# A new order of the stages in the two windowed-attention layers of a three-part transformer block

**Profiler page.** The page is one execution under the profiler, slowest core; times in us unless marked ns, Lnnn a source line. Parts: engine busy times, 40 slices in busy tenths (PEclk is TensorE's granted clock), DMA queues, the critical chain, the costliest instruction groups (busy, mean ns, idle before and its releaser), DMA issues.

```text
span 2194.3 us, 44849 instructions
## 1 busy us (share of the span) xinstructions
PE 2084.9 (95%) x13992; PEld 1478.4 (67%) x13992; DVE 1660.9 (76%) x3987; ACT 1484.5 (68%) x3418; POOL 1345.4 (61%) x1376
## 2 busy tenths in 40 slices
PE   3899999999999999978999999999989999999998
PEld 2444444444444444337898888788878888887887
DVE  4777788788888888548888888566388888876775
ACT  2288777788888888755777777554367777775443
POOL 0344565533444444377898887455379988875775
PEclk7699999999999999899999999999999999999999
DMA  7667777677667667325554545200065545451211
GB/s 162 107 127 152 147 147 138 143 151 152 148 147 160 158 149 151 116 90 137 120 122 106 117 106 132 76 20 6 4 146 110 123 106 119 105 125 49 63 58 44
DMA packets 201338, 248.92 MB, mean 113 GB/s; under 512 B 26584, under 2 KB 119512, under 8 KB 201112
## 3 DMA queue, kind: packets, MB, share of 16 engines
q1 hardware_dynamic: 198552, 237.68, 49.4%
q0 software_dynamic: 2560, 8.39, 1.0%
HBM read 97.47 MB, written 63.44 MB: 73 GB/s over the span
## 4 chain that ended last, share of the span: by engine, by line
PE 83%; DMA 4%; POOL 4%; DVE 3%; SPq 2%; ACT 2%; issue 2%; POOLq 0%; ACTq 0%; DVEq 0%
PE PS L495 14%; PE PS L497 13%; PE PS L496 13%; PE PS L616 10%; PE PS L600 9%; PE PS L583 5%; PE PS L685 5%; PE PS L709 5%; PE PS L694 4%; PE PS L669 2%; DMA QS<-NM 2%; DMA hs<-HL 1%; SPq L1476 1%; SPq L1508 1%; POOL TM L1266 1%
## 5 line engine op out<-in xcount | busy, mean ns | idle before, releaser
L1013 DVE TENSOR_REDUCE MX<-PS 128x1 f32<-128x512 f32 x1024 | 640.1, 682 | 166.1 <-PE PS L583 157.9
L837 ACT ACTIVATE PT<-PS 128x512 f32<-128x512 f32 x1024 | 551.2, 604 | 128.3 <-PE PS L600 124.0
L600 PE MATMUL PS<-QS,KS 50*128 50x512 f32 x1024 | 385.9, 459 | 17.5 <-DMA QS<-NM 11.9
L583 PE MATMUL PS<-KS,QS 48*128 48x512 f32 x1024 | 350.6, 448 | 27.7 <-DMA KS<-hs 24.6
L600 PEld LDWEIGHTS PS<-QS,KS 50*128 50x128 f32 x1024 | 165.7, 187 | 288.8 <-issue 200.2
L1381 POOL TENSOR_TENSOR PB<-PB,RC 128x512 f32<-128x512 f32 (+1 forms) x256 | 273.4, 1078 | 54.7 <-DVE RC L1135 54.7
L616 PE MATMUL PS<-PT,VP 128*17 128x512 f32 x2048 | 273.8, 607 | 1.3 <-ACT OT L844 0.6
L900 ACT ACTIVATE PB<-PB,NMf 128x256 f32<-128x256 f32 (+1 forms) x512 | 245.4, 490 | 12.6 <-DVE NMf L1126 12.3
L583 PEld LDWEIGHTS PS<-KS,QS 48*128 48x128 f32 x1024 | 171.9, 189 | 85.0 <-issue 47.4
L1126 DVE CUSTOM_DVE_ANT_0 PB<-PS,mk 128x256 f32<-128x256 f32 (+1 forms) x512 | 178.3, 386 | 57.8 <-PE PS L685 51.7
L1361 POOL TENSOR_TENSOR RI<-RI,mhalf 128x8 f32<-128x8 f32 x128 | 213.3, 1666 | 10.7
(11 more groups left out here) (182 smaller groups left out, 5060.2 us busy)
## 6 DMA issues: line engine op xcount, KB each, us to landing
qT<-QN SPq DMA_DIRECT2D x384, 128.0 KB, 2.3
hs<-HL SPq DMA_DIRECT2D x64, 512.0 KB, 4.1
kT<-kT SPq DMA_DIRECT2D x256, 128.0 KB, 2.5
QS<-hs SPq DMA_DIRECT2D x192, 128.0 KB, 4.9
KS<-hs SPq DMA_DIRECT2D x192, 128.0 KB, 7.6
od<-OT SPq DMA_DIRECT2D x64, 256.0 KB, 5.0
OC<-od SPq DMA_DIRECT2D x32, 256.0 KB
cst<-rs SPq DMA_DIRECT2D x32, 256.0 KB
```

Source lines behind the costliest of these rows:

```text
L583: pe.matmul(PS[:, bank, :], QS[rows, s, h // 2, qt * P:(qt + 1) * P], KS[rows, s, h // 2, :], start=True, stop=True).then_inc(fills("amax" ...
L600: pe.matmul(PS[:, bank, :], KS[rows, s, pair, kt * P:(kt + 1) * P], QS[rows, s, pair, :], start=True, stop=True).then_inc(fills("score", v ...
L837: act.activation(PT[:, kt % 2, 2 * i + half], PS[:, TURNS["score", vb, g, kt, half, i][0], :], ACT.Exp).then_inc(drains("score", vb, g, kt ...
L1013: dve.tensor_reduce(MX[:, vb % 2, h // 8, qt, c:c + 1], PS[:, TURNS["amax", vb, h, qt][0], :], AX, ALU.max).then_inc(drains("amax", vb, h, ...
```

**Old kernel.**

- time, median of 3 runs: 2196.5 us (2194.31 to 2196.94)
- profiled execution: its own time, span: 2196.5 us, 2194.3 us
- busy over the span: TensorE 95%, VectorE 76%, ScalarE 68%, GpSimd 61%
- chain that ended last: TensorE 83%, DMA 4%, GpSimd 4%, VectorE 3%
- 0 to 1110 us (first two sub-layers and the start of the third): TensorE busy 1038.12, granted clock 0.95
- 1250 to 1350 us (inside the first windowed layer): TensorE busy 100.00, VectorE 86.15, ScalarE 73.75, GpSimd 84.65, granted clock 1.00
- 1350 to 1450 us (layer's end, MLP begins): TensorE busy 92.48
- 1550 to 1600 us (MLP's end, second layer begins): TensorE busy 42.93
- 1750 to 1850 us (inside the second windowed layer): TensorE busy 99.65, VectorE 86.91, GpSimd 85.62
- 1950 to 2050 us (second layer's end): TensorE busy 92.12

**Reference program.**

```python
x = _layernorm(x + _L0_attn_ref(x, w_qkv, w_proj))               # 16 heads, full attention
x = _layernorm(x + _L0_xattn_ref(x, ctx_1024, ctx_1024, ...))    # 16 heads, cross attention
x = _layernorm(x + _L0_ffn_ref(x, ...))
...
def _layer(x, wqkv, qs, ksc, wo, lg, lb, w1, b1, w2, b2):        # twice in _L0_ffn_ref
    h = shift_token(x)
    q, k, v = jnp.split(h @ wqkv, 3, axis=-1)                    # 8 heads of 64
    q = l2norm(q) * qs
    k = l2norm(k) * ksc
    q, k = rotary_xpos(q, k)
    o = local_attention(q, k, v)     # window of 128, looks at itself and the one before
    x = x + o @ wo
    h = shift_token(x)
    ...                              # layer norm, gated MLP
    return x + h @ w2 + b2
```

**Change tried.**

`WINDOW_ORDER` gets another order, and some entries another step offset `k`. The entries are the same 63, and so are the functions that they call. On TensorE one step was

wval, wpt 0, wout, wqk 0, wscore 0, wqkt 0, wscore 1, wpt 1, wpt 2, wscore 2, wqkt 1, wscore 3, wpt 3, wtr, wpv 0, wpv 1, wqk 1

and becomes

wval, wpt 0, wpt 1, wout, wqk 0, wscore 0, wqkt 0, wscore 1, wqkt 1, wpv 0, wpt 2, wpt 3, wscore 2, wtr, wqk 1, wscore 3, wpv 1.

The queues of the other engines and the DMA issues are reordered too. Some other stages are placed by their index in this list (`place`), and so fall beside other entries.

```diff
--- before.py
+++ after.py
@@ -160,14 +160,13 @@
 
 
 WINDOW_ORDER = (
-    ("wval", None, -1), ("wpt", 0, 1), ("wscale", 2, 1), ("wout", None, 2), ("wqk", 0, -2), ("wscore", 0, 0), ("wqn", 1, -1), ("wqkh", 0, -1),
-    ("wqkt", 0, -1), ("wrecip", 1, 1), ("wswap", (0, 0), -1), ("wres", None, 2), ("wadd", 1, -1), ("wscore", 1, 0), ("wsq", 0, -2), ("wptc", 1, 1),
-    ("wmax", 0, 0), ("wpt", 1, 1), ("wexp", 0, 0), ("wscale", 3, 1), ("wswap", (0, 1), -1), ("wmax", 1, 0), ("wqkl", 0, -1), ("wqkh", 1, -1),
-    ("wptc", 2, 1), ("wptc", 3, 1), ("wswap", (1, 0), -1), ("wpt", 2, 1), ("wswap", (1, 1), -1), ("wsum", 0, -2), ("wmax", 2, 0), ("wqkl", 1, -1),
-    ("chore_lo", None, 0), ("wexp", 1, 0), ("wrot", 0, -2), ("wrn", 0, -2), ("wscore", 2, 0), ("wscale", 0, 0), ("wscale", 1, 0), ("wqn", 0, -2),
-    ("wqkt", 1, -1), ("wscore", 3, 0), ("wpt", 3, 1), ("wrecip", 0, 0), ("wadd", 0, -2), ("woh", None, 1), ("chore", None, -1), ("wol", None, 1),
-    ("wtr", None, -2), ("wtrl", None, -2), ("wtrh", None, -2), ("wsq", 1, -2), ("wpv", 0, 1), ("wexp", 2, 0), ("wv", None, -2), ("wsum", 1, -2),
-    ("wexp", 3, 0), ("wrn", 1, -2), ("wmax", 3, 0), ("wpv", 1, 1), ("wrot", 1, -2), ("wqk", 1, -2), ("wptc", 0, 0),
+    ("wsum", 1, -1), ("wval", None, -1), ("wpt", 0, 1), ("wrot", 1, -1), ("woh", None, 2), ("wpt", 1, 1), ("wout", None, 2), ("wres", None, 2),
+    ("wqk", 0, -2), ("wadd", 1, -1), ("wexp", 2, 1), ("wrn", 0, -2), ("wrecip", 1, 1), ("wv", None, -1), ("wmax", 0, 0), ("wexp", 3, 1),
+    ("wscale", 0, 0), ("wscale", 1, 0), ("wptc", 0, 1), ("wptc", 1, 1), ("wsum", 0, -2), ("wqn", 0, -2), ("chore", None, -1),
+    ("wsq", 0, -2), ("wqkh", 0, -1), ("wswap", (0, 0), -1), ("wscore", 0, 0), ("wqkl", 0, -1), ("wswap", (0, 1), -1), ("wrn", 1, -2), ("wexp", 0, 0), ("wqkt", 0, -1), ("wqkh", 1, -1), ("wswap", (1, 0), -1),
+    ("wptc", 2, 1), ("wmax", 1, 0), ("wqkl", 1, -1), ("wswap", (1, 1), -1), ("wscore", 1, 0), ("wrot", 0, -2), ("wrecip", 0, 0), ("wqkt", 1, -1),
+    ("wexp", 1, 0), ("wptc", 3, 1), ("wadd", 0, -2), ("wpv", 0, 1), ("wpt", 2, 1), ("wmax", 2, 0), ("wpt", 3, 1), ("wqn", 1, -2),
+    ("wscale", 2, 0), ("wscale", 3, 0), ("wsq", 1, -2), ("chore_lo", None, 1), ("wscore", 2, 0), ("wtr", None, -2), ("wtrl", None, -2), ("wtrh", None, -2), ("wmax", 3, 0), ("wol", None, 1), ("wqk", 1, -2), ("wscore", 3, 0), ("wpv", 1, 1),
 )
```

**After the run.** Slower: a run takes 0.92% more time than it did.

| | before | changed |
|---|---|---|
| median time | 2196.7 us (2194.3 to 2203.7) | 2221.2 us (2211.7 to 2229.7) |
| ratio, 95% interval | | 1.0092 (1.0063 to 1.0120), slower |
| profiled span | 2194.3 us | 2218.3 us |

A forecast was written before the change was run, and what follows sets the result against it. TensorE, never idle in the windowed layers' steady state, was taken as the bound. To 2196.5 us came about 10 us (0.15 us a step, 64 steps), nothing for fills and drains: 2206.5 us, predicted as 2206, range 2186 to 2240 us.

The forecast's parts named there:

- the late path: Windowed steps: VectorE and GpSimd work, 4.5 us, ends 0.1 to 0.5 us late for last transposes; loss 0.15 us a step.
- TensorE binds in steady state: Two windowed-attention layers: TensorE never stands still, busy 100.00 of 100 us from 1250 to 1350 us; steady part gains nothing.
- only fine packing could change it: Steady windowed steps: no instruction removed or added, so a gain needs matmul groups to pack more tightly; none expected.
- both orders pack alike: TensorE's windowed steps: both lists have the same number of switches between matmul groups, so no gain from packing.
- The fills and drains: Around the windowed layers, TensorE idled 7.5 us (1350 to 1450) and 7.1 us (1550 to 1600); winnable, but forecast at nothing.
- the faster case: Delays stay in slack; earlier values' eviction shortens entry into layer two, some 10 us: about 2187 us; faster chance 0.26.

**Why the prediction held in time and side, and where its reasons failed.**

**The side and the range.** The forecast was 2206 us within 2186 to 2240, slower with a chance of 0.57. Measured were 2221.2 us, a ratio of 1.0092 (1.0063 to 1.0120), so slower. The loss was 20 us by the ratio and 24.5 us by the medians, at least twice the 10 us forecast. That the side came true is in part luck: the late path from which it was derived does not bind, and a cost that the forecast had put at nothing made the kernel slower.

**That TensorE binds in steady state.** Right. It was busy for 100.00 of 100 us in the middle of the first windowed layer before and after the change, and the steady part gained nothing.

**That only fine packing could change it, and that both orders pack alike, because both have the same number of switches between groups of matmuls.** This is the step that failed, in the number and above all in the kind. The matmuls of a step stand in 13 groups (projections, output projection, transposes, scores, value product) before and in 14 in the changed order, 15 where the transposes of the input are among them. One more group alone costs nothing that shows: with both heads' values as one 128-column tile the changed order's steps took 10.18 us outside the value product, for 10.26 before. The value product is the only group with 128x64 weight tiles among groups of 128x128. The order before runs its two halves together, 32 instructions in 1.90 us; the changed one has other work between them, 16 and 16 in 1.03 us each. At each start and end of such a run the load of the next weights stops for 0.17 us though no semaphore is awaited (0.13 us or less where scores stand ahead), so each step has one more pair of stops. A step of 12.16 us spread to 12.50 us: 0.16 us in the value product, 0.12 in the transposes around it, 0.05 in projections.

The Trainium skill, "TensorEngine Tiling (Array Packing)", under Key Properties, says that changing the tiling mode, not just the tile, drains TensorE. The traces agree, with stops of 0.17 us (0.13 us or less behind scores) where 64-column tiles follow 128-column ones or the other way, and none where both heads' values were made one 128-column tile.

**That the path output projection, residual addition, rotation's sum, scaling, two divisions ends too late for the last transposes and costs 0.15 us a step.** The path exists and its length was right, but it does not bind in the changed kernel. It was put at 4.5 us. In the step looked at it ends at 1278.84 us, 4.48 us after the output projection gave way to the projection of q (1274.36). What failed is the time that it may take. The forecast gave all eight transposes 4.2 us (its terms add up to 4.13); they start after 4.33 us, at 1278.69, and the four that need the second division come some 0.4 us later still, so the path is about 0.3 us early and not 0.1 to 0.5 us late. Between 1150 and 1350 us no weight load waits for GpSimd for over 0.15 us. With the residual addition moved off the path the steady steps stayed at 12.51 us and the kernel took 2221.9 us. How little slack the path has was shown by joining the value product again on the changed order: 1.03 us of matmuls leave the place ahead of the transposes, TensorE waits for GpSimd, a step takes 13.14 us and the kernel 2252.5 us. Cutting the path there gave back only 12 of 31 us, to 2240.2 us, as a second chain, over the low part of k's eviction, then held up the next projection.

**The fills and drains, put at nothing.** Half right. The stretch from the last output projection of the second sub-layer to the first of the windowed layer went from 16.0 to 20.7 us. It was 20.7 or 20.8 us in all five kernels with the changed order and 16.0 to 16.3 in all three with the old one, so it belongs to the order. VectorE is busy for 18.95 us of 21 there, and TensorE for 16.43. Which entry of the list does it wasn't tried. The border between the layers gave back 0.6 us and not the 10 us of the faster case.

**The main cause.** Of the 24.0 us between the profiled spans 19.5 lie inside the windowed layers, and most of these, 12.5 us, come from splitting the value product. On the order of before, moving its first half alone, on TensorE alone, made the kernel 0.97% slower (0.68 to 1.25), as much as the whole change (0.92%). In that kernel the move also uncovered an eviction, worth up to 0.30 us in some steps; with this covered again by one swap of scores and transposes, four steps took 48.9 us, for 47.7 before and 49.1 in the changed kernel, the layers 12.5 us longer than before, and the kernel was 0.45% slower (0.22 to 0.68). So the split alone accounts for 1.2 of the 1.4 us that four steady steps lost. The rest of the loss in the layers is some 7 us of 19.5. About half of it is mainly the 0.2 us left of those steps. That has the size of a wait that the changed kernel shows in one step of four, where a weight load stops for 0.15 us behind VectorE's eviction of k's low part; that this is its cause was not tested. The other half lies in the last three steps of each layer. With the residual addition alone moved behind the rotation's sum in VectorE's queue these took 3.8 us less in the one profiled execution, though the kernel's time did not fall, so this too is a pointer and not shown. Nor could the changed order be made fast by undoing the split, because there the first half also serves as filler over two latencies.

**What to carry to other kernels.**

Where TensorE hardly waits, order its groups by the shape of their weight tiles: keep matmuls with narrow tiles in one run, and count each further run as some 0.3 us in the trace's own rows, start to start. Before such a run is joined or moved, look for what it hides: the same half of the value product that cost 0.34 us as a separate run covered about 1 us of waits of two chains. A full busy share of a pipelined engine does not say that it packs as well as it can, nor even that nothing awaits a semaphore: the changed kernel's TensorE is busy for 100.00 of 100 us, and in every fourth step a weight load waits 0.15 us for VectorE. Read the loads' own row, and compare the number of instructions in equal windows, here 816 and 796 in 100 us.

**What the runs showed of the hardware.**

Between groups with 128x128 weight tiles the loads did not stop for over 0.05 us whatever the neighbours' kind (projection, score, transpose), as long as no semaphore was awaited. A change from 128x64 tiles stopped them for 0.17 us each time, and so did a change to them behind transposes; behind scores it was 0.13 us, 0.07 in every fourth step. Within a run of 128x64 tiles, which goes to the upper and lower 64 output partitions in turn, there was no such stop: 32 instructions took 1.90 us, 0.059 each. The same number of instructions with 128x128 tiles took 0.109 us each (1.75 for 16), so the narrow tiles pay in spite of their ends: 2.06 us a step against 3.50.
